# Six short products of a constant tensor placed between the first group's steps on TensorE

### What does this kernel compute?

```python
x, cond                                   # (64, 64, 256), (64, 128)
dg, db = cond @ down_gamma, cond @ down_beta          # (64, 64) each
ug, ub = cond @ up_gamma, cond @ up_beta              # (64, 256) each
w_down = down_project[None] * dg[:, None, :] + db[:, None, :]
down   = einsum('bsd,bdh->bsh', x, w_down)
w_up   = up_project[None] * ug[:, None, :] + ub[:, None, :]
out    = x + (einsum('bsh,bhd->bsd', relu(down), w_up) + x)
```

### Which lines change?

TensorE's program gets a helper that issues products of `warm_sb` with its own first 64 columns into the unused second half-buffer of `down_ps`. It is called three times with two products each, around the first group's steps.

```diff
             pe.wait_ge(ident_ready, 1)
 
+            def keep_busy(count):
+                for _ in range(count):
+                    mm(down_ps[:, 1, 0:HALF], warm_sb[:, :], warm_sb[:, 0:HALF], start=True, stop=True)
+
...
             cond_transpose()
             transpose_x(0)
+            keep_busy(2)
             coef_rows()
+            keep_busy(2)
             down_product(0)
             row_sums(0)
+            keep_busy(2)
             transpose_x(1)
             ug_rows()
             down_product(1)
```

### What did one profiled run look like?

One profiled execution on the slowest core, in us unless ns is written; L12 is line 12 of the kernel. 1 busy time (PEld: TensorE's weight loads), 2 busy tenths in 40 slices (PEclk: granted clock), 3 DMA queues, 4 the chain that ended last, 5 costly groups with the idle time before them and its releaser, 6 DMA issues.

```text
span 43.4 us, 1068 instructions
## 1 busy us (share of the span) xinstructions
PE 33.9 (78%) x377; PEld 23.5 (54%) x377; DVE 28.4 (65%) x52; ACT 26.8 (62%) x70; POOL 29.0 (67%) x36
## 2 busy tenths in 40 slices
PE   0999699998999999999999999999999509200000
PEld 0997475665685767458867866765877106000000
DVE  2000423349582869878998998989999897998000
ACT  0291505108329899789699799689699569480000
POOL 3200004608254997699999999899998997999100
PEclk9999999999999999999999999999999999965555
DMA  0296999999999970420651502902901900832992
GB/s 0 68 267 166 321 282 345 372 356 336 347 407 411 396 290 26 160 81 15 241 226 36 221 0 109 373 8 87 392 19 57 407 26 0 358 132 117 390 381 77
DMA packets 4262, 9.02 MB, mean 208 GB/s; under 512 B 992, under 2 KB 1440, under 8 KB 4256
## 3 DMA queue, kind: packets, MB, share of 16 engines
q1 hardware_dynamic: 3728, 8.49, 53.0%
q10 hardware_dynamic: 528, 0.46, 3.2%
HBM read 4.75 MB, written 4.19 MB: 206 GB/s over the span
## 4 chain that ended last, share of the span: by engine, by line
PE 62%; DMA 8%; ACT 5%; POOL 5%; issue 3%; POOLq 3%; DVE 3%; SPq 2%; ACTq 0%
PE down_ps L433 20%; PE up_ps L464 17%; PE down_ps L446 15%; PE xT_ps L416 10%; DMA dp_sb<-in_L_cond_down_project 8%; POOL out_sb L157 5%; DVE up_ps L318 3%; POOLq L40 3%; ACT xT L206 3%; ACT ub_part L228 2%; SPq L125 1%; SPq L123 1%; ACT act L214 0%; ACT act_sum L219 0%; POOLq L155 0%
## 5 line engine op out<-in xcount | busy, mean ns | idle before, releaser
L157 POOL TENSOR_TENSOR out_sb<-out_sb,ub_part 128x512 f32<-128x512 f32 x15 | 18.9, 1274 | 0.5 <-ACT ub_part L228 0.3
L228 ACT ACTIVATE ub_part<-ub,act_sum 128x256 f32<-128x256 f32 x30 | 13.2, 499 | 0.3 <-ACT act_sum L219 0.2
L150 POOL TENSOR_TENSOR down_sum<-scaled 128x128 f32<-128x128 f32 (+1 forms) x11 | 6.4, 579 | 9.3 <-DVE scaled L300 8.5
L206 ACT ACTIVATE xT<-xT_ps 128x512 f32<-128x512 f32 (+1 forms) x11 | 8.6, 784 | 6.0 <-PE xT_ps L416 6.0
L318 DVE TENSOR_TENSOR up_ps<-up_ps,ug 128x512 f32<-128x512 f32 x16 | 10.6, 695 | 1.9 <-PE up_ps L464 1.9
L324 DVE SCALAR_TENSOR_TENSOR out_sb<-x_sb,up_ps 128x512 f32<-128x512 f32 x16 | 10.8, 682 | 1.1 <-ACT act_sum L219 1.0
L464 PE MATMUL up_ps<-up_sb,act 64*128 64x257 f32 x64 | 9.8, 410 | 1.6 <-DVE out_sb L324 1.6
L433 PE MATMUL down_ps<-xT,dp_sb 128*64 128x128 f32 (+1 forms) x88 | 9.4, 333 | 0.4 <-DMA dp_sb<-in_L_cond_down_project 0.2
L300 DVE TENSOR_TENSOR scaled<-down_ps,coef 128x256 f32<-128x256 f32 (+1 forms) x11 | 6.0, 542 | 3.3 <-PE down_ps L446 3.3
L464 PEld LDWEIGHTS up_ps<-up_sb,act 64*128 64x128 f32 x64 | 5.2, 185 | 4.8 <-ACT act L214 2.4
L433 PEld LDWEIGHTS down_ps<-xT,dp_sb 128*64 128x64 f32 x88 | 5.0, 136 | 3.0 <-issue 0.7
(11 more groups left out here) (24 smaller groups left out, 9.6 us busy)
## 6 DMA issues: line engine op xcount, KB each, us to landing
x_sb<-in_x SPq DMA_DIRECT2D x5, 512.0 KB, 7.6
out<-out_sb SPq DMA_DIRECT2D x5, 512.0 KB, 2.7
x_sb<-in_x SPq DMA_DIRECT2D x6, 256.0 KB, 4.7
out<-out_sb SPq DMA_DIRECT2D x5, 256.0 KB, 2.1
out<-out_sb ACTq DMA_DIRECT2D x1, 256.0 KB, 2.3
up_sb<-in_L_cond_up_project ACTq DMA_DIRECT2D x2, 64.0 KB, 3.7
up_cond<-in_L_cond_up_gamma SPq DMA_DIRECT2D x1, 128.0 KB, 4.1
up_cond<-in_L_cond_up_beta SPq DMA_DIRECT2D x1, 128.0 KB, 3.8
```

Source lines behind the costliest of these rows:

```text
L150: nc.gpsimd.tensor_tensor(down_sum[:, g % 2, 0:cols], scaled[:, g % 2, 0:cols], scaled[:, g % 2, cols:2 * cols], ALU.add).then_inc(down_su ...
L157: nc.gpsimd.tensor_tensor(out_sb[:, tiles, :], out_sb[:, tiles, :], ub_part[:, n % UB_SLOTS], ALU.add).then_inc(out_ready, 1)
L206: nc.scalar.activation(xT[:, g % 2, 0:2 * cols].rearrange("d (m r p) -> d r m p", r=2, p=HALF), xT_ps[:, :, 0:cols].rearrange("d r (m p) - ...
L228: nc.scalar.activation(ub_part[:, n % UB_SLOTS, j, :], ub[:, :], ACT.Copy, scale=act_sum[:, n, j:j + 1]).then_inc(ub_part_ready, 1)
```

### What were the times without the change?

| | before |
|---|---|
| time, median of 2 executions | 45.67 us (45.33 to 46.02) |
| time of the profiled execution | 45.24 us |
| its span in the trace | 43.4 us |
| TensorE busy | 33.9 us (78%) |
| VectorE, ScalarE, GpSimd busy | 28.4, 26.8, 29.0 us |
| granted TensorE clock, mean | 0.94 |

### What did the forecast say?

TensorE was taken to bound the kernel almost wholly from 5.3 to 33.9 us. 0.2 us for the first two pairs plus 0.4 us for the third, less about 0.1 us slack, gave 0.5 us: 46.2 us, range 45.5 to 46.7 us.

### Faster or slower?

New time over old: 1.0278, so slower.

| | before | after |
|---|---|---|
| median of all timed executions | 45.61 us (10) | 48.75 us (11) |
| lowest to highest | 45.31 to 47.31 us | 46.51 to 54.37 us |
| ratio, short executions only | | 1.0278 (1.0215 to 1.0341) |

In its short executions the kernel became slower by 2.8%, 1.26 us (0.0278 x 45.5); its median is 3.1 us longer. The ratio leaves out the long executions of both kernels. The trace taken first is of a long one (50.59 us, span 48.8 us). It shows the mechanism of the long ones; the second trace, of a 46.79 us execution, shows that of the 1.26 us.

The account below looks back on a forecast made before the run.

Parts of the forecast that it names:

- the cost of the two pairs at the head: Before the first group's down product: the first two added pairs partly fill idle time and start it 0.2 us later.
- the place and the passing on: After group 0's row sums: third pair meets no hole, adds 0.4 us; ScalarE's copy passes it on, no later hole.
- a pair at 0.4 us: Each added pair on TensorE: 128x128 weight loads about 0.11 us apart, estimated 0.4 us, between 0.2 and 0.5 us.
- A gain by the clock is unlikely: Whole start stretch: granted clock 1.00, group 0 steps as long as late ones; slower warm-up loads lie before the added work.
- executions in which TensorE stays slow around 5 us: Holes around 5 us keep TensorE at warm-up speed in some executions; then about 45.3 us; no separate chance given.

Follow-up runs that it names:

- the repeat of the change: The changed kernel run once more with no edit, for a second trace: 46.64, 46.79, 51.47 and 53.05 us; ratio 1.0278 (1.0233 to 1.0324).

### Why was the prediction wrong?

The forecast was 46.2 us, 0.5 us slower, and at most 46.7 us. The short executions took 46.5 to 46.9 us, 1.26 us more than before, and the median of all was 48.75 us. The direction and the place were right. The step that failed is the cost of the two pairs at the head: they were put at 0.2 us, with the clock's part in it at nothing.

**The main cause.** The six products take 1.91 us of TensorE's time (0.73 + 0.59 + 0.59 us in a 46.79 us execution) on a stretch where TensorE paces the kernel, and only about 0.3 us of that fell into holes. The transposes of the second group start 1.61 us later in that trace than in the one before, and the span is 1.6 us longer. The 1.26 us are the difference over the short executions; the trace of before is of a 45.24 us execution, one of the shortest. The median is higher, 48.75 us, because in 9 of 17 executions more was lost: in the traced one of 50.59 us TensorE stayed at the lower of its two clock levels until about 14 us, past all the added products.

**Right: the place and the passing on.** The prediction said that the last two products fill no hole and that nothing behind takes a shift back. With them alone the kernel took 45.9 us, 1.0102 times the time before (0.46 us for a forecast 0.4 us), and in the traces of the 46.79 us execution and of the last pair alone the shift at the second group's transposes (1.61 and 0.73 us) is the growth of the span (1.6 and 0.7 us).

**Mis-sized: a pair at 0.4 us.** The prediction multiplied the spacing of 128x128 weight loads, 0.11 us, by four. The spacing is right: at full rate the four loads of a pair stand 0.11 us apart, 0.52 us from the start of the first to the end of the last. What it missed is the end of the pair. The first load of the next step comes 0.26 us behind the start of the pair's last load, so a pair takes 0.59 us:

```profile
7.41 0.52 PEld L387 LDWEIGHTS down_ps<-warm_sb 128*128 128x128 f32 x4 [0.17 <-issue]
8.00 0.33 PEld L420 LDWEIGHTS xT_ps<-ident,x_sb 64*128 64x128 f32 x8
```

Twice the columns changed the 0.59 us to 0.64 us, half the weight width to 0.23 us: the weights set the price, as the prediction assumed.

**Wrong: the first two pairs at 0.2 us net.** With these two alone the shortest execution lay 0.7 us over the median before. In the 46.79 us execution of the whole change the first group's down product starts 1.03 us later than before (6.39 against 5.36 us). With pairs of 0.59 us the forecast's own path would have given about 0.57 us (an estimate: 4.45 + 0.59 + 0.3 + 0.59 = 5.93 us). Most of the rest is the rate. The prediction counted a hole of 0.27 us between the loads of the first group's transposes and those of the coefficients, read off one trace of the kernel before:

```profile
4.04 0.39 PEld L416 LDWEIGHTS xT_ps<-ident,x_sb 64*128 64x128 f32 x8
4.71 0.32 PEld L394 LDWEIGHTS up_ps<-condT,down_cond 128*64 128x64 f32 x8 [0.27 <-DVE condT L286]
```

In the 46.79 us execution the loads of the same transposes take 0.57 instead of 0.39 us, and the first added pair can start only at 4.68 us: next to nothing is left of the hole. The pair itself takes 0.73 instead of 0.59 us.

**Wrong: "A gain by the clock is unlikely", with no loss by it in the sum.** The prediction took from one trace that the slow speed lies wholly before the added work. It did name executions in which TensorE stays slow around 5 us, but only in the kernel before, where filling the holes would help; the change turned them to a loss. In the 46.79 us execution the transposes of the first group and a part of the first added pair still run at the low rate, and in long executions so does everything up to 10 or 14 us. With the last pair alone, where nothing is added before 6.5 us, the weights of the coefficient products still loaded in 224 instead of 136 ns (medians). The granted clock reads 1.00 throughout and shows none of it; equal weight loads of 310 to 333 ns and of 188 ns do, at the levels of 1.2 and 2.4 GHz. In the 50.59 us execution three pairs took 3.14 us and the kernel's own steps took 1.6 to 1.9 times as long: the down product 1.05 against 0.66 us, the row sums 0.85 against 0.44 us. That is how a step reached at 8.90 us before came to be reached at 14.27 us. The Trainium skill, in "TensorE: Matmul & The Clock Gate", section "What's actually happening", says that "the default state is throttled, and activity releases the throttle". The traces agree in part: loads of 333 ns in the first products, of 186 to 192 ns later, and a rise that came inside the warm-up when the warm-up was made twice as long. But in the 50.59 us execution the profile has TensorE busy without a pause from 4 to 12 us (2.00 of every 2.00 us), and the rate stays low all that time.

**What is shown, and what is open.** That the long executions are late rises of the rate is shown in two traces, with the rise at about 14 and 10.3 us. That the first two added pairs are enough to bring them is shown: with those two alone three of four executions were above 48 us, against none of 24 of the kernel before. That the last pair alone brings none rests on four executions. With twelve warm-up products, so that the rate rises before the added ones, the four executions lay between 48.08 and 48.85 us, on another chip than the repeat of the change. What property of the products delays the rise is open. With 128 columns one of six executions was above 48 us, with narrow weights none of four; but the counts are small, and in the one trace with narrow weights the rate still rose only at about 6.7 us. Whether the four executions of the kernel before at 46.9 to 47.35 us are late rises too is open, as none was traced. The executions of 53 to 54 us were never traced.

### What carries over to other kernels?

A filler product costs what its weights cost: here four float32 loads of 128x128 took 0.59 us with 64 columns behind each and 0.64 us with 128, and loads half as wide 0.23 us. Put it in a hole only if the hole is there in more than one execution and is longer than that price. While TensorE may still be at its low rate, filler at the head of the kernel costs nearly twice as much (1.05 against 0.59 us for a pair here); look at the length of equal records, early and late, and at the spread of the executions, before calling the clock settled.

### What was not expected of the hardware?

- With 64 columns in place of 128 a product of these weights was hardly cheaper: 0.59 against 0.64 us a pair at full rate. At the low rate four records of 64 columns took 1.05 us (0.26 us each), and the twelve warm-up records of 128 columns 2.93 us (0.24 us each).
- The rise to the full rate moved by many us between executions of one program: it came inside the first added pair (4.7 to 5.5 us) in one trace of the changed kernel and at about 14 us in the other, and the kernel gave 46.5 to 54.4 us. The granted clock was 1.00 on both sides of the rise.
